# Projections moved to steps 59 and 60, tiles without gaps, an earlier flag and strip warm-up in a fused attention and expert layer

## The diff under test

The projections of batch 0 go to steps 59 and 60 and write bank 7, and the tiles take steps 18 to 56 in a row. Steps 59 and 60 use the third pair of banks. Before step 0 the flag of batch 0 is worked out ahead of the third split and set ahead of the maxima of the logits, and ScalarE saves the third and fourth projections before it rounds their rests. The warm-up matmuls between the heads of step 0 are four strips of 32 columns of weights each in place of two full ones. The count of earlier tokens of each expert is summed over the tiles on VectorE, by doubling, so that one matmul takes the place of 15.

```diff
@@ -82,10 +82,10 @@
 BIASES = GV + D
 ETILES = (TOK * TOPK + EXPERTS * (P - 1)) // P
 DRAIN = 2
-TILE_STEPS = [s for s in range(18, 59) if s not in (37, 45)]
+TILE_STEPS = [*range(18, 57)]
 TURN = {(NHG, 3): 0, (NHG, 4): 1}
-PROJECT = {(NHG, 5): 0, (NHG + 1, 5): 1}
-ADD = {(NHG, 5): 0, (NHG + 1, 5): 1}
+PROJECT = {(ITERS - 1, 3): 0, (ITERS - 1, 4): 1}
+ADD = {(ITERS - 1, 3): 0, (ITERS - 1, 4): 1}
 SCATTER = {5: [(0, 0, 8), (0, 8, 9)], 6: [(0, 9, 12)], 7: [(0, 12, 15)], 8: [(0, 15, 16), (1, 0, 3)], 9: [(1, 3, 5)],
            10: [(1, 5, 8), (1, 8, 9)], 11: [(1, 9, 12)], 12: [(1, 12, 16)]}
 Y_ORDER = [*range(NCH - HALVES, NCH), *range(NCH - HALVES)]
@@ -96,12 +96,10 @@
 RING = 4
 X_SLOTS = -(-ETILES // RING) * RING
 XCOLS = D + 2
-WIDE_STEPS = [0, 1, 2, 7, 8, 9, 10, 12, 13, 14, 15, 16, 17, 61, 62, 63]
+WIDE_STEPS = [0, 1, 2, 7, 8, 9, 10, 12, 13, 14, 15, 16, 17, 59, 60, 61, 62, 63]
 GROUP = 4
 METAS = 3 * GROUP
 W3S = 2 * RING
-
-CHUNK_STEPS = [it * GROUPS + g for it, g in PROJECT]
 
 assert GROUPS % RING == 0 and HALVES == 2
 assert len(TILE_STEPS) == ETILES and TILE_STEPS[-1] + DRAIN <= ITERS * GROUPS - PAIRS
@@ -249,6 +247,7 @@
         onehot = sb("onehot", [P, TOPK, TILES, EXPERTS])
         mask = sb("mask", [P, TILES, EXPERTS], BF16)
         count_b = sb("count_b", [P, EXPERTS], BF16)
+        earlier = [sb(f"earlier{i}", [P, TILES, EXPERTS], BF16) for i in range(2)]
         cmp = sb("cmp", [P, TILES * EXPERTS])
         pairs = sb("pairs", [P, EXPERTS, EXPERTS])
         cmp_e = sb("cmp_e", [1, ETILES, EXPERTS])
@@ -309,7 +308,7 @@
         TILE_BANK, GV_BANK = 5, 6
         SUM_BANKS, SUM_COL, WARM_BANKS, LOGIT_BANKS = (2, 7), (0, 2 * P), (3, 7), (7, 4)
         RANK_BANK, V_BANKS = 5, (2, 3, 5, 6)
-        PROJ_BANKS = 6, 6, 4, 5, 6
+        PROJ_BANKS = 7, 7, 4, 5, 6
 
         ps_y, ps_b12 = ps[:, TILE_BANK, P:2 * P], ps[:, TILE_BANK, 0:GV // P * ETILES]
 
@@ -339,6 +338,7 @@
 
         logit_ready, logit_saved, wdiff_ready, wexp_ready = (
             sem("logit_ready"), sem("logit_saved"), sem("wdiff_ready"), sem("wexp_ready"))
+        earlier_clear = sem("earlier_clear")
         mask_ready, rank_ready, slots_ready, experts_ready = (
             sem("mask_ready"), sem("rank_ready"), sem("slots_ready"), sem("experts_ready"))
         hot_ready, b12_ready, b12_saved = sem("hot_ready"), sem("b12_ready"), sem("b12_saved")
@@ -626,6 +626,8 @@
             link(pool.tensor_tensor(fardelta_b[:, 2:3], fardelta[:, 2:3], fardelta_b[:, 1:2], ALU.subtract))
             pool.tensor_copy(fardelta[:, 3:3 + PARTS], fardelta_b[:]).then_inc(delta_ready, 1)
             pool.memset(onec[:], 1.0).then_inc(ones_ready, 1)
+            for i in range(2):
+                pool.memset(earlier[i][:, 0:1], 0.0).then_inc(earlier_clear, 1)
             pool.memset(ones[:], 1.0).then_inc(ones_ready, 1)
 
             pool.iota(xn_row[:].bitcast(I32)[:, :, D], pattern=[[P, TILES]], base=0, channel_multiplier=1).then_inc(ids_ready, 1)
@@ -850,6 +852,7 @@
             load_k(act, 0, 0)
             for n in (2, 3):
                 save_qk(n)
+            for n in (2, 3):
                 save_mid(n)
 
             act.wait_ge(const_stored, 16)
@@ -966,14 +969,21 @@
 
             def route():
 
+                dve.wait_ge(earlier_clear, 2)
                 dve.tensor_tensor(tmp_s[:], top8[:, :, 1], top8[:, :, 0], ALU.subtract).then_inc(wdiff_ready, 1)
                 link(dve.tensor_copy(topf[:], topi[:, :, 0:TOPK]))
                 iota_e = iota[:, 0:EXPERTS].unsqueeze(1).broadcast_to([P, TILES, EXPERTS])
                 for k in range(TOPK):
                     last = dve.tensor_tensor(onehot[:, k, :, :], iota_e, topf[:, :, k:k + 1].broadcast_to([P, TILES, EXPERTS]), ALU.is_equal)
                 link(last)
+                dve.tensor_tensor(earlier[0][:, 1:TILES], onehot[:, 0, 0:TILES - 1, :], onehot[:, 1, 0:TILES - 1, :], ALU.add)
                 link(dve.tensor_tensor(mask[:], onehot[:, 0, :, :], onehot[:, 1, :, :], ALU.add))
-                link(dve.tensor_reduce(ntiles[:], mask[:].rearrange("p t e -> p e t"), AX, ALU.add))
+                dve.tensor_reduce(ntiles[:], mask[:].rearrange("p t e -> p e t"), AX, ALU.add)
+                for i, n in enumerate((1, 2, 4, 8)):
+                    src, dst = earlier[i % 2], earlier[(i + 1) % 2]
+                    if n > 2:
+                        dve.tensor_copy(dst[:, n // 2:n], src[:, n // 2:n])
+                    link(dve.tensor_tensor(dst[:, n:TILES], src[:, n:TILES], src[:, 0:TILES - n], ALU.add))
 
                 dve.tensor_copy(count_b[:], ntiles[:]).then_inc(mask_ready, 1)
 
@@ -1031,10 +1041,10 @@
             weigh_bound(0)
             save_logits(0)
             bias_room()
+            compare_bound(0)
             split(2)
-            compare_bound(0)
+            set_flag(0)
             largest(0)
-            set_flag(0)
             split(3)
 
             def weigh():
@@ -1347,6 +1357,11 @@
                 for _ in range(n):
                     mm(ps[:, bank, 0:P], ident, ident, start=True, stop=True)
 
+            def keep_strips_warm(bank):
+
+                for strip in range(0, P, 32):
+                    mm(ps[strip:strip + 32, bank, 0:P], ident[:, strip:strip + 32], ident, start=True, stop=True, tile_position=(0, strip))
+
             def router_logits(b):
 
                 for t in range(BLOCKS):
@@ -1436,10 +1451,7 @@
                 pe.wait_ge(before_ready, 1)
                 flat = mask[:].rearrange("p t e -> p (t e)")
                 mm(ps[:, GV_BANK, 0:TILES * EXPERTS], before[:], flat, start=True, stop=False)
-                for t in range(1, TILES):
-
-                    mm(ps[:, GV_BANK, t * EXPERTS:TILES * EXPERTS], ones[:], flat[:, 0:(TILES - t) * EXPERTS], start=False,
-                       stop=(t == TILES - 1))
+                mm(ps[:, GV_BANK, 0:TILES * EXPERTS], ones[:], earlier[0][:].rearrange("p t e -> p (t e)"), start=False, stop=True)
                 mm(ps[:, RANK_BANK, 0:EXPERTS], ones[:], count_b[:], start=True, stop=True).then_inc(rank_ready, 1)
 
             def attend(it, g, j2):
@@ -1449,6 +1461,8 @@
                     pe.wait_ge(probs_ready, it * BANKS + (g + 1) * 2 * HG)
                     if g == 0 and it == 0:
                         pe.wait_ge(logit_saved, BATCH)
+                    if (it, g) == (ITERS - 1, PAIRS):
+                        pe.wait_ge(out_ready, HALVES)
                     if g == 0 and it % NHG == 0:
                         pe.wait_ge(v_placed, (it // NHG + 1) * BLOCKS)
                     if jp == 0 and it > 0:
@@ -1500,10 +1514,6 @@
                 if m >= 1:
 
                     pe.wait_ge(gv_saved, m)
-                for k in range(HALVES):
-                    if TILE_STEPS[m] == CHUNK_STEPS[k] + 1:
-
-                        pe.wait_ge(out_ready, k + 1)
                 for f in range(GV // P):
                     for strip in range(0, P, 32):
                         last = mm(ps[strip:strip + 32, GV_BANK, f * P:(f + 1) * P], w12_ring[:, r, f * P + strip:f * P + strip + 32],
@@ -1532,7 +1542,7 @@
 
                     pe.wait_ge(out_ready, 2 if k > HALVES - 1 else 1)
                 if k < HALVES:
-                    pe.wait_ge(gv_saved, TILE_STEPS.index(CHUNK_STEPS[k] - 1) + 1)
+                    pe.wait_ge(pv_saved, (ITERS - 1) * HALVES)
                 if k == HALVES:
                     pe.wait_ge(pv_saved, ITERS * HALVES - 1)
                 pe.wait_ge(oT_ready, k + piece + 1)
@@ -1577,7 +1587,7 @@
                         last.then_inc(scores_ready, 1)
                     if first == 2:
                         pe.wait_ge(rest_saved, 2 * NCH)
-                        keep_warm(WARM_UP_FIRST, WARM_BANKS[1])
+                        keep_strips_warm(WARM_BANKS[1])
                     if h == 0 and out_m is not None:
                         expert_out(out_m)
                     if h == 2 and m is not None:
```

## The program it belongs to

```python
xn = _layernorm(x)                                  # x: [2, 1024, 128]
# attention: 16 heads of 8 columns
scores = jnp.einsum('bihd,bjhd->bhij', q, k) / jnp.sqrt(jnp.float32(D_K))
scores = scores + jnp.transpose(bias, (2, 0, 1))[None]      # bias = rel_bias[clip(i - j + 128, 0, 256)]
attn = jax.nn.softmax(scores, axis=-1)
out = jnp.einsum('bhij,bjhd->bihd', attn, v).reshape(B, S, D) @ W_out + b_out
# experts: 8, the two best of each token
topv, topi = jax.lax.top_k(xt @ Wg.T, 2)
w = jax.nn.softmax(topv, axis=-1)
h = jax.nn.silu(xt @ W1.T + b1) * (xt @ W2.T + b2)  # of each expert, 256 wide
eo = h @ W3.T + b3
result = x + out + sum_of_the_two(w * eo)
```

## Where the time went without the edit

| | before |
|---|---|
| median of 3 runs | 341.81 us (339.52 to 341.9) |
| the profiled execution, its time | 339.98 us |
| its span | 338.2 us |
| its mean granted TensorE clock | 0.989 |
| TensorE (PE) busy | 321.5 us, 95% |
| ScalarE (ACT) busy | 296.3 us, 88% |
| VectorE (DVE) busy | 238.2 us, 70% |
| GpSimd (POOL) busy | 205.9 us, 61% |
| chain that ended last, by engine | PE 71%, ACT 16%, DVE 9% |

### Profiler output for the unedited kernel

The page is one execution under the profiler, slowest core; times in us unless marked ns, Lnnn a source line. Parts: engine busy times, 40 slices in busy tenths (PEclk is TensorE's granted clock), DMA queues, the critical chain, the costliest instruction groups (busy, mean ns, idle before and its releaser), DMA issues.

```text
span 338.2 us, 13857 instructions
## 1 busy us (share of the span) xinstructions
PE 321.5 (95%) x5571; PEld 170.3 (50%) x5571; DVE 238.2 (70%) x662; ACT 296.3 (88%) x530; POOL 205.9 (61%) x271
## 2 busy tenths in 40 slices
PE   4997989998999999999999999999999999999995
PEld 4675434333333365556555655455546555555443
DVE  7997678787389438983499637993398727993384
ACT  1895697999999999999999988999989998999990
POOL 8577600677776256667676764467735776668192
PEclk9997899999999999999999999999999999999999
DMA  6478499744256645655454834455552736520354
GB/s 177 93 220 257 142 199 162 233 134 155 88 137 190 112 131 152 149 162 125 136 128 140 189 104 112 128 119 168 106 167 86 167 117 151 158 60 19 103 165 125
DMA packets 71597, 47.90 MB, mean 142 GB/s; under 512 B 31238, under 2 KB 65350, under 8 KB 71515
## 3 DMA queue, kind: packets, MB, share of 16 engines
q1 hardware_dynamic: 67993, 41.33, 49.0%
q0 software_dynamic: 2272, 4.69, 4.0%
q10 hardware_dynamic: 1266, 0.98, 1.3%
HBM read 35.19 MB, written 11.98 MB: 139 GB/s over the span
## 4 chain that ended last, share of the span: by engine, by line
PE 71%; ACT 16%; DVE 9%; issue 2%; DMA 1%; ACTq 0%; DVEq 0%
PE ps L1575 24%; PE ps L1461 23%; ACT probs L878 13%; PE ps L1509 10%; PE ps L1522 5%; DVE ps L1059 4%; PE ps L1348 4%; ACT probs L882 2%; DVE xn_row L939 1%; PE ps L1542 1%; DVE toep L996 1%; DMA const_f<-in_consts 1%; PE ps L1354 1%; DVE absmax L1002 1%; PE ps L1525 1%
## 5 line engine op out<-in xcount | busy, mean ns | idle before, releaser
L878 ACT ACTIVATE probs<-ps 128x512 f32<-128x512 f32 x384 | 200.9, 616 | 16.2 <-DVE ps L1059 11.7
L1575 PE MATMUL ps<-q_aug,k_aug 128*32 128x512 bf16 x2048 | 151.8, 381 | 1.4 <-ACT probs L882 0.6
L1461 PE MATMUL ps<-probs,v_aug 128*32 128x512 f32 x1008 | 130.7, 594 | 4.9 <-ACT probs L878 4.9
L1575 PEld LDWEIGHTS ps<-q_aug,k_aug 128*32 128x32 bf16 x2048 | 52.5, 96 | 100.9 <-ACT probs L878 52.1
L1059 DVE SCALAR_TENSOR_TENSOR ps<-ps,ndelta,toep 128x256 f32<-128x256 f32 (+2 forms) x160 | 74.3, 513 | 27.9 <-PE ps L1575 26.3
L1059 DVE SCALAR_TENSOR_TENSOR ps<-ps,toep 128x384 f32<-128x384 f32 (+2 forms) x160 | 64.0, 449 | 19.0 <-PE ps L1575 16.5
L882 ACT ACTIVATE probs<-ps 128x1024 f32<-128x1024 f32 x64 | 62.8, 1032 | 6.7 <-PE ps L1575 6.7
L738 POOL TENSOR_TENSOR gated<-gv_sb 128x256 f32<-128x256 f32 x39 | 28.5, 731 | 48.8 <-DVE gv_sb L1201 48.1
L706 POOL DMA_INDIRECT xslot_dram<-xn_row,slot x32 | 31.3, 978 | 31.6 <-DMA xslot_dram<-free_rows 21.5
L712 POOL DMA_INDIRECT y_dram<-ytok,meta x39 | 39.2, 1006 | 14.6 <-DVE ytok L1212 9.1
L1461 PEld LDWEIGHTS ps<-probs,v_aug 128*32 128x32 f32 x1008 | 29.4, 110 | 31.7 <-ACT probs L878 11.6
(11 more groups left out here) (145 smaller groups left out, 227.6 us busy)
## 6 DMA issues: line engine op xcount, KB each, us to landing
w_ring<-in_w_t SPq DMA_DIRECT2D x39, 256.0 KB, 3.2
w_ring<-in_w_t SPq DMA_DIRECT2D x39, 128.0 KB, 2.6
q_aug<-parts_dram SPq DMA_DIRECT2D x144, 32.0 KB
k_aug<-parts_dram SPq DMA_DIRECT2D x45, 96.0 KB
toep<-ext_dram SPq DMA_DIRECT2D x4, 768.0 KB, 6.6
parts_dram<-room SPq DMA_DIRECT2D x8, 384.0 KB, 3.5
xslot_dram<-free_rows SPq DMA_DIRECT2D x4, 650.0 KB, 13.2
room<-xslot_dram SPq DMA_DIRECT2D x36, 64.0 KB
```

The lines of the kernel that those rows point to most:

```text
L878: act.activation(p[:, j2 * CHUNK:(j2 + 1) * CHUNK], ps[:, bank + j2, :], ACT.Exp, scale=QSCALE).then_inc(probs_ready, 1)
L1461: last = mm(ps[32 * h:32 * h + VROW, PV_BANKS[c], :], v_aug[:, b * BLOCKS + j, at:at + VROW], probs[:, (g % 2) * HG + h, j2 * CHUNK:(j2 + ...
L1575: last = mm(ps[strip:strip + 32, score_bank(it, g, h) + j2, :], k_aug[:, h, j * P + strip:j * P + strip + 32], q_aug[:, h, c * CHUNK:(c + ...
```

## Timing with the edit

Change in run time: -1.3%.

The changed kernel takes 335.74 us (median of 4 executions, 335.33 to 336.17) where the kernel before takes 341.18 us beside it (4 executions, 339.52 to 341.9): a ratio of 0.9868, with a 95% interval of 0.9834 to 0.9903. Timed once more among the experiments, unaltered, it took 336.88 us (10 executions, 335.76 to 338.75) beside 339.8 us, a ratio of 0.9918 (0.9884 to 0.9951). So the gain is real, 0.8% to 1.3% by the two ratios. By the medians it is 5.4 us on the first occasion and 2.9 us on the second; the two intervals overlap, so that a difference between the occasions is not shown. The ratios are not the quotients of the medians (0.9841 and 0.9914), which lie inside the same intervals.

The account below looks back on a forecast made before the run. It took the flag chain on VectorE to bound the start and TensorE the tile steps; -3.0 - 0.7 + 0.4 - 0.5 = -3.8 us if the clock holds, weighted to -3.4, from 341.81 to 338.4 us, range 335.0 to 341.0.

Parts of the forecast that it names:

- The flag: Before step 0: flag set earlier, TensorE idles 1 us, not 2; scores start 3.0 us earlier, or 1.1 if the clock falls.
- The clock as a chance of one in three: Router logits before step 0: one in three that TensorE's clock falls, so scores start only 1.1 us earlier.
- its two cases: Start before step 0: clock holds, logits take 1.9 us, scores 3.0 us earlier; clock falls, 1.1 us earlier.
- Strips: Between the heads of step 0: ScalarE idles 0.89 us behind two full warm-up matmuls; strips gain 0.7 us.
- The slower way: Steps 0 to 3: strips leave TensorE at the lower clock, some 7 us lost, 345 us; slower by over 1%: 0.06.
- Counting by doubling: Count of heads: 14 matmuls, 0.45 us, go; 1.3 us of VectorE work is added; with slack, 0.4 us lost.
- The steps: Steps 57, 58 run at 4.23 us, not 4.81; 59, 60 hide projections; 39, 47 lose gaps up to 0.49; 0.5 gained.

## Afterwards

### Why the prediction was right, and which of its steps were not

The forecast was a gain of 3.4 us, to 338.4 us. The changed kernel took 335.74 us where the kernel before took 341.18 us, and 336.88 us beside 339.8 us when both were timed again: 5.4 and 2.9 us less.

The main cause is the earlier flag, with TensorE's clock kept up through the router logits. In the traces the first scores of step 0 start at 30.95 us and not 34.27, 3.3 us of the 4.7 us by which the span is shorter. With only the order of the start put back they start at 35.43 us and the kernel takes 339.2 us, 0.5% below before, where the changed kernel is 0.8% to 1.3% below. Behind it come the strips and the moved steps, and which of these is the larger is not shown. In traces the strips are worth 1.4 us in step 0 where the clock is low and less where it is up, and with full warm-up matmuls put back alone the kernel took 339.37 us, 0.5% below before. The moved steps are worth 0.8 to 1.7 us in traces; alone on the kernel before they gave 339.04 us beside 339.98 us, and taken out of the changed kernel they left a ratio to before of 1.0 the first time and 0.9939 the second. These ratios do not rank the three parts: what each costs when it is taken out overlaps with the others.

- **The flag, forecast -3.0 us with the clock up, -1.1 with it down.** Right in mechanism, 3.3 us in the trace. TensorE's idle time before the logits fell from 2.04 to 0.45 us, where the prediction had 1 us. 1.4 us of the gain is that the logits start earlier. One reason is that two tiny VectorE products of the flag no longer stand beside GpSimd's long additions: in the kernel before they took 0.98 and 1.08 us and ended with GpSimd's two additions of 1.14 us each, after the change 0.22 and 0.35 us, and with the order put back the second took 1.07 us again. The Trainium skill, "SBUF — State Buffer", Who interferes with whom, states that a VectorE instruction with two SBUF inputs contends with a GpSimd instruction that reads SBUF; the trace agrees, 0.98 against 0.22 us for the same product. The other 1.9 us is the clock, tested by keeping TensorE busy through the old wait: the logits then took 1.95 us and not 3.18, and the first scores started at 32.95 us. That kernel as a whole gained nothing (340.79 us beside 340.98), as its trace lost 1.5 us in a stop of TensorE in step 6 and 0.7 us at the end: a start that is won is not yet a time that is won.
- **The clock as a chance of one in three.** Right to weigh, and near the count. Of the 14 timed executions of the changed kernel nine had a mean granted clock of 0.998 or more and five one of 0.994 or 0.995; of the 63 executions of the kernel before that were timed beside the experiments none was above 0.995. But a fall did not come where the prediction put it: in the two profiled executions of the new start in which the clock fell, it fell at about 30.4 and 31.4 us, at the end of the logits and behind them, and they took 1.95 us in both. One of these was the changed kernel itself, where the fall cost 0.6 us and not the 1.9 us that the prediction set between its two cases. The Trainium skill, "TensorE: Matmul & The Clock Gate", What's actually happening, states that the chip's watch on TensorE runs freely and does not start anew with the kernel, so that the same kernel varies from run to run; that is in line with these traces, which cannot show the watch itself. The weighting was also miscounted: two parts of -3.8 us and one of -1.9 us give -3.2 us and not -3.4.
- **Strips, forecast -0.7 us.** The term was too small: the trace gains 1.7 us in step 0 (5.03 - 3.32). Not all of it is the strips, as the clock was up in this trace and down in that of the kernel before; with the strips and the clock equally low step 0 gained 1.4 us. The forecast counted ScalarE's one hole of 0.89 us and left out that step 0 was long because the low clock made each full pair of warm-up matmuls take 1.2 us. With strips two heads stand 1.26 to 1.28 us apart at the low clock, with full matmuls 2.10 to 2.13 us.
- **The slower way, strips leaving the clock low to step 3.** It did not come: with the order put back and the strips kept, the clock was down when step 0 began and full from 38 us on.
- **Counting by doubling, forecast +0.4 us.** 0.13 us in the trace (the lead fell from 5.15 to 5.02 us), and 0.12 or 0.13 us in each of the seven traces of kernels that count so. TensorE waited 0.51 us for VectorE and saved nearly as much.
- **The steps, forecast -0.5 us.** 0.4 us between steps 57 and 63, near the forecast, but partly by luck, as two of its steps were wrong. Steps 57 and 58 gained 1.25 us, near the 1.16 us of the prediction (two steps at 4.23 us and not 4.81). Steps 59 and 60 did not hide the projections: they took 1.0 us longer than before. And the loss of up to 0.49 us each at steps 39 and 47, which it set against this, did not come: over the steps around each projection both kernels take the same time. Another 0.4 us came at the end of the span, which the sum did not have (from the last products on 9.9 us and not 10.4): the span ends about 6.1 us after GpSimd's last addition in every trace, and with the tiles two steps earlier these additions no longer wait for their rows.
- **What the sum lacked: the transfers and the scatters.** It took every microsecond of the start as kept. The trace gives 1.3 us back between steps 4 and 19: 0.45 us ahead of step 9, where TensorE waits for keys, 0.5 us at steps 17 and 18, where VectorE waits for GpSimd behind its scatters, 0.3 us in step 11 without a cause found, and 0.1 us in step 5. The scatters did not move with the start: the clears of their slots landed between 60.0 and 63.1 us in the nine traces that show it, at 60.6 us before and 60.3 us after, and 32 scatters follow, 42.8 to 42.9 us in all in every trace, then the tokens, and these lead to the first tile. With the kernel as changed, that path is touched (a wait of 0.3 us); in three variants, where the clears, the last scatter or the tokens landed later, it made TensorE wait 0.8 to 2.6 us at step 18, and the keys of step 8 cost up to 2.6 us.

The sum of -3.8 us came near the trace's -4.7 us by errors that cancel: against the forecast the flag was 0.3 us better, the strips and the clock in step 0 1.0, the counting 0.3 and the steps with the end 0.3 us, and 1.3 us was taken back. The timed 335.74 us lies inside the stated range of 335.0 to 341.0 us, close to its lower end; that it did is in part luck. What stays open: how the gain divides between order, strips and moved steps in the timed medians; the 0.3 us lost in step 11; the stops in step 6; why the keys and the clears land later in some executions; and what fills the 6.1 us behind GpSimd's last addition.

### What to carry to other kernels

When a start is made earlier, look at once for work that is timed by something else, here 2.6 MB of clears on full DMA engines and a train of scatters that takes about 42.8 us in every trace: it is the next limit. A wait ahead of dense matmuls costs its own length and then the time at the lower clock, so the two must be counted together, and fillers must be light enough that they cost little when the clock is low. Where a program's single times spread by 3 us, as here, one profiled execution proves a mechanism and not the size of a part: repeat the unaltered kernel beside the variants before reading a cause into their medians.

### What the runs showed of the hardware

- The same instructions before step 0 left the clock up in some executions and let it fall at about 30.4 or 31.4 us in others; this alone moved the start of step 1 by 0.6 us with strips. Nine of 14 timed executions of the changed kernel had a mean granted clock of 0.998 or more, and none of 63 of the kernel before.
- A VectorE product of 16 numbers took 1.08 us beside a GpSimd addition of 128x512 elements, and 0.35 us beside short ones.
- In ten traces the span ended 6.08 to 6.17 us after GpSimd's last addition, while it ended 2.4 to 3.8 us after VectorE's, whose result is stored last.
- With the DMA engines full from 42 us on, SyncE took 9.26 us to issue four transfers of 650 KB that it began 1.9 us earlier, and 7.56 us otherwise: the last was issued at 46.1 us in both cases, and the four landed only 0.3 to 0.5 us earlier. From the start of the last scatter's instruction on GpSimd to its landing it took 4.85 to 5.72 us, in the five traces whose chain shows it.
